# One-hot operations two to a pair, x loaded ahead of the small inputs with its statistics on ScalarE, eleven of 98 key comparisons on ScalarE

## The diff under test

1. The three one-hot operations of a group are issued one by one, two behind each comparison, from pair 4 to pair 78 (`HOT_STEP`, `one_hot(j)` takes one operation); the wait for a free place in the ring stands now before `hot`. TensorE multiplies a group behind the pair in which its last operation is made.
2. ScalarE issues x and then nothing more. The eleven small inputs are issued by SP, behind three zeroed tiles and a wait for x. Sums of x and of the squared deviations are made on ScalarE (50 operations with an accumulator), a mean on DVE at pair 12 and the scale at pair 31.
3. Pairs 20, 24, ..., 60 are compared on ScalarE: four operations that make |key - own key|, and one relu(1 - distance) into `same`. `KBANKS` is three, since bank 3 takes the products and the pieces of `low`.
4. `passed`, `low`, normalisation, table and degrees are at other places: normalisation from block 66, table from block 84. The table is copied unscaled and multiplied by `dis` in 25 operations at block 170. The first layer waits for it tile by tile.
5. GpSimd reads the registers of a chunk ahead, in two sets, and those of the first before it waits for `w_ready`.

```diff
-KBANKS = 4
+KBANKS = 3
...
-DEG_STEP = 3
-DEG_ROUNDS = -(-len(DEG_COLS) // DEG_STEP)
+HOT_FIRST, HOT_STEP = 4, 2
+HOT_LAST = HOT_FIRST + (3 * len(DEG_COLS) - 1) // HOT_STEP
-LOW_CHUNK = DEG_ROUNDS + 5
-T_DEG, T_VAR, T_APPLY, T_TAB, TAB_STEP = (DEG_ROUNDS + 2) * CH, (DEG_ROUNDS + 6) * CH, (DEG_ROUNDS + 7) * CH, 116, 3
+LOW_CHUNK = 8
+P_MEAN, P_PASSED, P_SHIFT, P_DEG = 12, 14, 31, HOT_LAST + 4
+T_APPLY, T_TAB, TAB_STEP, T_DEG, T_SCALE = 66, 84, 3, 2 * P_DEG, 2 * P_DEG + 6
+
+ACT_FIRST, ACT_LAST, ACT_STEP = 20, 64, 4
+def by_act(p):
+    return ACT_FIRST <= p < ACT_LAST and (p - ACT_FIRST) % ACT_STEP == 0
+def act_pairs(p):
+    return sum(by_act(k) for k in range(p))
+def hot_pair(i):
+    return HOT_FIRST + (3 * i + 2) // HOT_STEP
...
+        if t == 3:
+            sp.wait_ge(x_in, 32)
+            for k, a in enumerate((g["gw1"], g["gw2"])):
+                sp.dma_start(wmat[:, k, :, :], a.rearrange("(k p) d -> p k d", p=P)).then_inc(small_in, 16)
...
         sp.dma_start(adj[t * VSIZE:(t + 1) * VSIZE, :].rearrange("(p f) a -> p (f a)", p=P),
...
+    def load_needs(n):
+        pool.reg_load(regs[2 * (n % 2)], even_need[0:1, n:n + 1])
+        pool.reg_load(regs[2 * (n % 2) + 1], odd_need[0:1, n:n + 1])
...
     for n in range(CHUNKS + 1):
         if n < CHUNKS:
+            if n == 0:
+                load_needs(0)
             pool.wait_ge(w_ready, n + 1)
-            pool.reg_load(regs[0], even_need[0:1, n:n + 1])
-            pool.reg_load(regs[1], odd_need[0:1, n:n + 1])
-            even = pool.snap(regs[0], min_val=16, max_val=16 * (VT // 2))
-            odd = pool.snap(regs[1], min_val=16, max_val=16 * (VT // 2 + 1))
+            even = pool.snap(regs[2 * (n % 2)], min_val=16, max_val=16 * (VT // 2))
+            odd = pool.snap(regs[2 * (n % 2) + 1], min_val=16, max_val=16 * (VT // 2 + 1))
             pool.wait_ge(blanked[0], even)
             pool.sem_inc(cells_blank, 1)
             pool.wait_ge(blanked[1], odd)
             pool.sem_inc(cells_blank, 1)
             place(n, 0)
+            if n + 1 < CHUNKS:
+                load_needs(n + 1)
...
-    def chunk(n):
-        for s in range(n * CH, (n + 1) * CH):
-            if s % 2 == 0:
-                compare(s // 2)
-            if 0 <= s - T_APPLY - 1 < PAIRS:
-                guard_h(s - T_APPLY - 1)
-        if n > 1:
-            weigh(n - 1)
-
-    def one_hot(i):
+    hi_at = {}
+
+    def one_hot(j):
+        i, part = divmod(j, 3)
         c = DEG_COLS[i]
-        if i >= DRING:
-            dve.wait_ge(hot_used, i - DRING + 1)
-        dve.tensor_tensor(hot_hi[:, i % 2, :, :], hi_ref[:, :, :],
-                          dst_hi[:, c:c + DG].rearrange("p (a g) -> p a g", a=1).to_broadcast([P, NT, DG]),
-                          ALU.is_equal).then_inc(v, 1)
-        n[0] += 1
-        at = n[0]
-        dve.tensor_tensor(hot[:, i % DRING, :, :], lo_ref,
-                          dst_lo[:, c:c + DG].rearrange("p (a g) -> p a g", a=1).to_broadcast([P, P, DG]),
-                          ALU.is_equal)
-        dve.wait_ge(v, at)
-        dve.tensor_tensor(hot_w[:, i % DRING, :, :, :],
-                          hot_hi[:, i % 2, :, :].rearrange("p (a n) g -> p a n g", a=1).to_broadcast([P, 3, NT, DG]),
-                          w_parts[:, :, c:c + DG].rearrange("p k (a g) -> p k a g", a=1).to_broadcast([P, 3, NT, DG]),
-                          ALU.mult).then_inc(hot_ready, 1)
-
-    chunk(0)
+        if part == 0:
+            dve.tensor_tensor(hot_hi[:, i % 2, :, :], hi_ref[:, :, :],
+                              dst_hi[:, c:c + DG].rearrange("p (a g) -> p a g", a=1).to_broadcast([P, NT, DG]),
+                              ALU.is_equal).then_inc(v, 1)
+            n[0] += 1
+            hi_at[i] = n[0]
+        if part == 1:
+            if i >= DRING:
+                dve.wait_ge(hot_used, i - DRING + 1)
+            dve.tensor_tensor(hot[:, i % DRING, :, :], lo_ref,
+                              dst_lo[:, c:c + DG].rearrange("p (a g) -> p a g", a=1).to_broadcast([P, P, DG]),
+                              ALU.is_equal)
+        if part == 2:
+            dve.wait_ge(v, hi_at[i])
+            dve.tensor_tensor(hot_w[:, i % DRING, :, :, :],
+                              hot_hi[:, i % 2, :, :].rearrange("p (a n) g -> p a n g", a=1).to_broadcast([P, 3, NT, DG]),
+                              w_parts[:, :, c:c + DG].rearrange("p k (a g) -> p k a g", a=1).to_broadcast([P, 3, NT, DG]),
+                              ALU.mult).then_inc(hot_ready, 1)
+
+    def pair(p):
+        if not by_act(p):
+            compare(p)
+        j = (p - HOT_FIRST) * HOT_STEP
+        for k in range(HOT_STEP):
+            if 0 <= j + k < 3 * len(DEG_COLS):
+                one_hot(j + k)
+        if p == P_MEAN:
+            dve.wait_ge(x_sum, NT)
+            dve.tensor_scalar(x_off[:, :], x_tot[:, :], -1.0 / D, None, ALU.mult).then_inc(x_mean, 1)
+        if p % 2 and p > 4:
+            weigh(p // 2 - 1)
+        for k in range(2):
+            if 0 <= 2 * p + k - T_APPLY - 1 < PAIRS:
+                guard_h(2 * p + k - T_APPLY - 1)
...
+    for p in range(2, PAIRED):
+        pair(p)
+        if p == P_PASSED:
+            for k in range(SC):
+                ins = dve.tensor_scalar(passed[:, k, :], low[:, 0:NT * P], end_dst[:, k, 1:2], None, ALU.is_gt)
+            ins.then_inc(passed_ready, 1)
+        if p % 2 and 0 <= p // 2 - LOW_CHUNK < LOWS:
+            k = p // 2 - LOW_CHUNK
+            a = k * BANK
+            w = min(BANK, NT * P - a)
+            dve.wait_ge(low_ps, k + 1)
+            dve.tensor_tensor(low[:, a:a + w], low[:, a:a + w], bank(3, 0, w), ALU.add).then_inc(low_ready, 1)
+        if p == P_SHIFT:
+            dve.wait_ge(std_ready, 1)
+            link(dve.reciprocal(rstd[:, :], rstd[:, :]))
+            dve.tensor_tensor(shift0[:, :], x_off[:, :], rstd[:, :], ALU.mult).then_inc(shift_ready, 1)
+        if p == P_DEG:
...
-            dve.wait_ge(x_in, 32)
-        for t in range((c - at_chunk) * 7, min(NT, (c - at_chunk + 1) * 7)) if c >= at_chunk else ():
-            link(dve.bn_stats(stats[:, 0, :], xin[:, t, :]))
-            ins = dve.bn_aggr(mv[:, t, :], stats[:, 0, :])
-            if t < NT - 1:
-                link(ins)
-            else:
...
+    act.wait_ge(x_in, 32)
+    for t in range(NT):
+        act.activation(h[:, t, :], xin[:, t, :], ACT.Copy, accum_out=x_tot[:, t:t + 1]).then_inc(x_sum, 1)
+    act.wait_ge(x_mean, 1)
+    act.wait_ge(x_sum, NT)
+    for t in range(NT):
+        act.activation(h[:, t, :], xin[:, t, :], ACT.Square, bias=x_off[:, t:t + 1], accum_out=x_tot[:, t:t + 1]).then_inc(x_dev, 1)
+    act.wait_ge(x_dev, NT)
+    act.activation(rstd[:, :], x_tot[:, :], ACT.Sqrt, bias=eps[:, 0:1], scale=1.0 / D).then_inc(std_ready, 1)
...
-        act.activation(tab[q][:, t, :], bank(6, 0, D), ACT.Copy,
-                       scale=dis[:, t:t + 1]).then_inc(tab_ready[q], 1)
+        if q == 0:
+            act.activation(tab[0][:, t, :], bank(3, 0, D), ACT.Copy).then_inc(prod_read, 1)
+        else:
+            act.activation(tab[1][:, t, :], bank(6, 0, D), ACT.Copy,
+                           scale=dis[:, t:t + 1]).then_inc(tab_ready[1], 1)
+
+    def act_compare(p):
+        act.wait_ge(keyrow_ps, p + 1)
+        if act_pairs(p):
+            act.wait_ge(same_by_act, act_pairs(p))
+        for k in range(2):
+            for half in range(2):
+                c = col(2 * p + k, half)
+                ins = act.activation(key_gap[:, k, half, :], bank(p % KBANKS, k * SBE, (k + 1) * SBE), ACT.Abs,
+                                     bias=key[:, c:c + 1], scale=-1.0).then_inc(apart, 1)
+        act.wait_ge(apart, 4 * act_pairs(p + 1))
+        act.wait_ge(wsum_ps, 2 * (p - MRING) + 2)
+        act.activation(same[:, p % MRING, :, :, :].rearrange("p s h q -> p (s h q)"),
+                       key_gap.rearrange("p s h q -> p (s h q)"), ACT.Relu, bias=ones_f[:, 0:1], scale=-1.0).then_inc(same_by_act, 1)
...
-                act.wait_ge(dis_ready, 1)
+        if s == T_SCALE:
+            act.wait_ge(dis_ready, 1)
+            act.wait_ge(prod_read, NT)
+            for t in range(NT):
+                act.activation(tab[0][:, t, :], tab[0][:, t, :], ACT.Copy, scale=dis[:, t:t + 1]).then_inc(tab_ready[0], 1)
...
+    def wait_same(p):
+        if by_act(p):
+            pe.wait_ge(same_by_act, act_pairs(p + 1))
+        else:
+            pe.wait_ge(same_ready, p + 1 - act_pairs(p + 1))
...
+        if s % 2:
+            for i in range(len(DEG_COLS)):
+                if hot_pair(i) == s // 2 - 1:
+                    degrees(i)
         if s % CH == CH - 1:
-            r = s // CH - 2
-            if 0 <= r < DEG_ROUNDS:
-                for i in range(r * DEG_STEP, min(len(DEG_COLS), (r + 1) * DEG_STEP)):
-                    degrees(i)
...
-    pe.wait_ge(tab_ready[0], NT)
+            if k == 0:
+                pe.wait_ge(tab_ready[0], s + 1)
```

84 lines of the change are left out of this document (33 added, 51 removed).

## The computation

```python
h = layernorm(x)
ew = clip(abs(edge_weight), 1e-06)
dis = rsqrt(segment_sum(ew, dst) + 1.0)
for W, b, g, be in ((W1, b1, g1, be1), (W2, b2, g2, be2)):
    xw = h @ W
    agg = segment_sum((dis[src] * ew * dis[dst])[:, None] * xw[src], dst)
    h = relu(layernorm(agg + (dis * dis)[:, None] * xw + b, g, be)) + h
x = x + h
x = x + ffn(layernorm(x))
```

## Where the time went without the edit

| | |
|---|---|
| Median of 3 runs | 1297.34 us (1297.24 to 1298.89) |
| The profiled execution | 1299.26 us, span 1297.5 us |
| Mean granted clock of TensorE | 0.958 |
| Busy shares of the span | PE 86%, weight loads 73%, DVE 60%, ACT 22%, POOL 49% |
| Scatter transfers on GpSimd | 391, from 35.88 to 597.5 us |
| Zeroed tiles | 26 transfers of 1600 KB, issued from 4.8 to 117.8 us |

### Its profile

How to read it: one execution, slowest core, us unless ns; L and a number is a source line. 1 busy time by engine, 2 the same in 40 slices (tenths; PEclk the granted TensorE clock), 3 DMA queues, 4 the chain that set the end, 5 groups by cost and what they waited for, 6 DMA issues and landing times. The chain is left out here.

```text
span 1297.5 us, 19246 instructions
## 1 busy us (share of the span) xinstructions
PE 1110.8 (86%) x6434; PEld 952.6 (73%) x6436; DVE 776.2 (60%) x2155; ACT 281.1 (22%) x613; POOL 638.4 (49%) x628
## 2 busy tenths in 40 slices
PE   1888239999999996878899999999994299999967
PEld 1667117888888885757778888888883299999964
DVE  8999979713443432223426888888877345554536
ACT  0000063301111111111211111111111033333337
POOL 3788777777777777773000111111111255555525
PEclk9999999999999998788979999999997599999989
DMA  9998004043333313132035544444535622222236
GB/s 352 407 400 336 1 1 153 8 153 122 133 110 123 111 64 102 52 102 102 0 118 185 204 141 170 153 174 148 179 123 170 210 67 74 72 74 70 72 103 231
DMA packets 76191, 180.75 MB, mean 139 GB/s; under 512 B 28914, under 2 KB 58236, under 8 KB 66364
## 3 DMA queue, kind: packets, MB, share of 16 engines
q1 hardware_dynamic: 43016, 150.21, 32.0%
q0 software_dynamic: 19776, 15.76, 4.6%
q10 hardware_dynamic: 13300, 13.53, 3.3%
HBM read 122.12 MB, written 57.33 MB: 138 GB/s over the span
## 5 line engine op out<-in xcount | busy, mean ns | idle before, releaser
L425 POOL DMA_INDIRECT weights_by_cell<-w_cell,cell x391 | 442.7, 1132 | 142.5 <-issue 116.1
L1087 PE MATMUL ps<-x_rows,w 128*128 128x256 f32 x1300 | 304.2, 389 | 29.7 <-DMA w<-weights_by_cell 29.4
L1087 PE MATMUL ps<-w 128*128 128x256 f32 x1300 | 303.4, 385 | 1.1 <-ACT w L815 1.1
L1087 PEld LDWEIGHTS ps<-x_rows,w 128*128 128x128 f32 x1300 | 251.9, 196 | 66.3 <-DMA w<-weights_by_cell 31.8
L1087 PEld LDWEIGHTS ps<-w 128*128 128x128 f32 x1300 | 243.4, 192 | 32.6 <-ACT w L815 2.6
L477 POOL DMA_INDIRECT token_and_home_of_slot<-pair,slot_id x50 | 49.6, 991 | 357.3 <-DVE slot_id L746 349.4
L1400 DVE TENSOR_SCALAR hidt<-ps,b1t 128x128 f32<-128x128 f32 x232 | 65.3, 344 | 96.0 <-PE ps L1261 96.0
L575 DVE TENSOR_TENSOR layer<-ps,w 128x1024 bf16<-128x1024 f32 x98 | 116.0, 1218 | 1.2 <-PE ps L929 0.7
L1273 PE MATMUL ps<-w,hidt 128*128 (+1 forms) x464 | 109.8, 380 | 0.0
L1261 PEld LDWEIGHTS ps<-xt,w1s 128*128 128x128 f32 x880 | 107.0, 192 | 2.8
L1261 PE MATMUL ps<-xt,w1s 128*128 128x128 f32 x880 | 107.1, 275 | 0.0
(11 more groups left out here) (233 smaller groups left out, 1294.9 us busy)
## 6 DMA issues: line engine op xcount, KB each, us to landing
w<-weights_by_cell SPq DMA_DIRECT2D x49, 1600.0 KB, 7.2
...
weights_by_cell<-w_cell,cell POOLq DMA_INDIRECT x391
...
```

The source lines that it names most:

```text
L425: pool.indirect_dma_start(adj[:, :], bass.IndirectOffsetOnAxis(ap=cell[0:m, c:c + 1].bitcast(U32), axis=0), w_cell[0:m, n, half * CH + j:h ...
L1087: mm = pe.matmul(bank(k % 2, 0, D), ring[:, place_of(k), s * P:(s + 1) * P], tab[q][:, s, :], start=(s == 0), stop=(s == NT - 1))
```

## Measured

Faster: a run takes 2.5% less time than it did.

The kernel after takes **1265.8 us** (median of 4 runs, 1264.1 to 1268.1) beside 1297.6 for the kernel before on the same chip: ratio 0.9754, 95% interval 0.9737 to 0.9771, 31.8 us faster. The forecast was 1277.7 with a range of 1255 to 1293: the sign and the range hold, and the gain is 12 us larger than forecast. The profiled execution took 1265.9 us, with a span of 1264.1.

The account below looks back on a forecast made before the run. GpSimd's issue of the 391st scatter transfer was taken to bound the kernel. 15 more transfers by 245 us, at 1.30 us each, bring the end 19.6 us earlier: 1299.3 to 1279.7, less 1.9 to the median, 1277.7 us; range 1255 to 1293.

Parts of the forecast that it names:

- What bounds: First layer: TensorE waits 48 us for GpSimd's scatter transfers; the issue time of the 391st transfer moves the kernel's end.
- In the plain stretches I expect one transfer per pair: Pairs with two one-hot operations behind a comparison: one GpSimd scatter transfer each, 1.95 us, better than 2.9, worse than 1.27.
- to the end of the run: A GpSimd transfer starting inside DVE's run of one-hot operations is held until the run ends, finishing 0.93 us later.
- Two to a pair as the source of the gain: DVE's one-hot operations in runs of two, not nine: more GpSimd transfers get through, 136 before 245 us against 121.
- rival 1: GpSimd's transfer waits for one DVE operation, not the run: 154 transfers, 33 more, 43 us, 1255 us; chance 0.17.
- the forecast's own range: Whole kernel: a narrower range of 1268 to 1287 us around the forecast of 1277.7, given chance 0.62.
- The sum: GpSimd: 15 more transfers by 245 us, the rest at 1.30 us each, so the last comes 19.6 us earlier.
- Stage end unchanged: The stage in which pairs are worked ends where it did, near 245 us; TensorE's stage end moves by 2.
- TensorE's room: First layer: by its own pace TensorE has 48 us of room, so it is not in the way.
- Registers ahead: GpSimd's first transfer starts near 32.2 us instead of 35.88, three transfers more; later reads cost nothing.
- Small loads: SP's queue: eleven loads take 15 us (bounds 8 and 35), `unplaced` lands at 142; TensorE and DVE have 8 us slack.
- Statistics: ScalarE gains 50 operations at 0.54 us, 27 us (19 to 55); sums ready about 40 us, before DVE asks at 52.

Follow-up runs that it names:

- e1_nine: The kernel after with its one-hot operations again nine in a row, at every second pair, the rest as changed: 1257.1 us, ratio 0.9684 to the kernel before.
- e3_regs: The kernel after with GpSimd's register reads of a chunk again behind its wait for `w_ready`: 1265.3 us, ratio 0.9744 to the kernel before.

## Looking back

### Why the prediction was right, and where not

- **What bounds.** Right. Last transfer 32.9 us earlier, time 31.8 earlier. Only 29.4 of the 48 us called waiting are TensorE's idle time before loads in the kernel before; the six row tiles with such a wait take 125 us in place of 79 (six at 13.2), and the 17 us that aren't idle time go with a lower clock (0.83 to 0.93 in stretches of 20 us from 480 on).
- **"In the plain stretches I expect one transfer per pair".** Right to 66 us: 14 transfers in 29 us, 2.07 us each against 1.95. Wrong from 66 us on, and this is the step that failed in the prediction. The prediction took "to the end of the run" from the rounds of before for all stretches. From the first wait of DVE for TensorE's `low` (65.8 us) most transfers get in at an operation's end. That gave 42 transfers from 37 to 103 us for 36 expected, 21 to 133.3 for 17, and 81 from there to 245 for 79. The stretch that went as predicted gave one transfer over the kernel before, and the two behind it 27.
- **Two to a pair as the source of the gain.** Not borne out. `e1_nine` puts the nine in a row back, keeps the rest and is 0.7% faster. What else in the change lets transfers in early is not isolated; DVE's waits are the candidate. The time fell into the range because the range was drawn wide enough for rival 1 (1255); the forecast's own range missed it.
- **Rival 1** was closer in mechanism than its chance of 0.17: behind 66 us it mostly holds. By it 154 transfers begin by 245 us; 148 did, 136 were forecast, with 130 to 140 named as the sign of being right.
- **The sum.** 27 transfers more by 245 us, at 1.30 each, is 35.1; measured 32.9. The forecast had 15 at 1.30, 19.6.
- **Stage end unchanged.** Right: results of the first layer from 262.1 where they began at 259.9. One sum in it doesn't come out: 13 x 1.74 us plus a comparison of 2.6 from 103 us end at 128, not at 133; DVE begins pair 42 at 130.0.
- **TensorE's room.** Right: 48 us of room less 33 left some, and 8.1 us of waiting for loads are still there.
- **Registers ahead.** Right: start at 32.51 for 32.2, four transfers by 37 us, and the reads were what stood there (3.21 us). That `e3_regs` undoes the reads ahead and loses only 0.9 of the 3.4 us is because holding the zeroed tiles back, which the prediction gave no worth here, goes with reads of 0.76 us.
- **Small loads.** Mis-sized: issued in 7.7 us where 15 were taken, just under the lower bound of 8. ScalarE waits for `unplaced` 7.3 us, until 140.04 (142 forecast), and TensorE is not covered as thought: it stands 5.9 us there, from 137.5 to 143.4.
- **Statistics.** 0.40 us a sum and 0.49 a square where 0.54 was taken; an operation with its sum shows a second row of 0.19, and the next operation starts 0.09 behind the start of that row. ScalarE's comparison takes 1.57 + 1.15 = 2.7 us for 2.6. TensorE waits 21.3 us for them where 12 were taken.

ScalarE, and SyncE's queue, in order of time:

```profile
29.79 0.40 ACT L836 ACTIVATE w<-w 128x256 f32<-128x256 f32 x1
30.10 0.19 ACT L836 ACTIVATION_READ_ACCUMULATOR w<-w 128x1 f32 x1
30.19 0.40 ACT L836 ACTIVATE w<-w 128x256 f32<-128x256 f32 x1
...
140.04 0.38 ACT L848 ACTIVATE ht<-ps 128x256 f32<-128x256 f32 x1 [7.30 <-DMA token_and_home_of_slot<-x_rows]
140.59 1.57 ACT L867 ACTIVATE w<-ps,w 128x256 f32<-128x256 f32 x4
142.19 1.15 ACT L871 ACTIVATE layer<-w,ones_f 128x1024 bf16<-128x1024 f32 x1
...
29.43 0.90 SPq L345 DMA_DIRECT2D wmat<-in_L_gnn_W_dram  x2
35.77 1.36 SPq L351 DMA_DIRECT2D gbias<-in_L_ffn_gate_b_dram  x1
130.62 1.30 SPq L357 DMA_DIRECT2D token_and_home_of_slot<-x_rows  x1
```
